# Attention and FFN on one core: the down products scaled by ScalarE and added by GpSimd

## The diff under test

DVE made a tile's output in one operation from PSUM: down products times the row scale `yscale`, plus `x1`. Now, for tiles 0 to 6, ACT at m = 114 scales the products into a new buffer `y_scaled`, and POOL at m = 116 adds `x1` from SBUF. Tile 7 stays on DVE. The bank psG and the scale are released by ACT's operation instead of by the finished output.

```diff
+ACT_Y, POOL_Y = 114, 116
...
+        y_scaled = sb("y_scaled", [P, L])
...
-                    take(BANK_DOWN, s_out, u + 1)
+                    take(BANK_DOWN, *((s_yscaled, u + 1) if u < T - 1 else (s_out, T)))
...
+                u = tile_at(m, ACT_Y)
+                if u is not None and u < T - 1:
+                    act.wait_ge(s_y, u + 1)
+                    act.wait_ge(s_ysc, u + 1)
+                    if u:
+                        act.wait_ge(s_out, u)
+                    act.activation(y_scaled[:, :], banks[BANK_DOWN][:, 0:L], ACT.Copy,
+                                   scale=yscale[:, 0:1]).then_inc(s_yscaled, 1)
...
                 u = tile_at(m, DVE_OUT)
-                if u is not None:
-                    dve.wait_ge(s_y, u + 1)
-                    dve.wait_ge(s_ysc, u + 1)
-                    if u >= 2:
-                        dve.wait_ge(s_st[u % 2], DMA * (u // 2))
+                if u == T - 1:
+                    dve.wait_ge(s_y, T)
+                    dve.wait_ge(s_ysc, T)
+                    dve.wait_ge(s_out, T - 1)
+                    dve.wait_ge(s_st[u % 2], DMA * (u // 2))
                     dve.scalar_tensor_tensor(out=y_sb[:, u % 2, :], in0=banks[BANK_DOWN][:, 0:L], scalar=yscale[:, 0:1],
                                              in1=x1[:, u % 2, :], op0=ALU.mult, op1=ALU.add).then_inc(s_out, 1)
...
-                        pool.wait_ge(s_out, u)
+                        pool.wait_ge(s_yscaled, u)
                     pool.tensor_tensor(h_sig[:, :], h_rec[:, :], cr[:, :], ALU.mult).then_inc(s_hsig, 1)
...
+                u = tile_at(m, POOL_Y)
+                if u is not None and u < T - 1:
+                    pool.wait_ge(s_yscaled, u + 1)
+                    if u >= 2:
+                        pool.wait_ge(s_st[u % 2], DMA * (u // 2))
+                    pool.tensor_tensor(y_sb[:, u % 2, :], y_scaled[:, :], x1[:, u % 2, :], ALU.add).then_inc(s_out, 1)
```

More of the change, by code:

```diff
@@ L260, in build @@
         s_y = sem("down_done")
+        s_yscaled = sem("down_scaled")
         s_out = sem("out_made")
@@ L867, in _ @@
                         dve.wait_ge(s_hq, u)
-                        dve.wait_ge(s_out, u)
+                        dve.wait_ge(s_yscaled, u)
                         dve.tensor_tensor(h_sig[:, :], h_rec[:, :], cr[:, :], ALU.mult).then_inc(s_hsig, 1)
```

## What the kernel has to compute

```python
# x, ctx: (16, 64, 256); 8 heads of 8 channels; the 256 positions are the sequence
x = x + gamma * attention(layernorm(x), ctx, ctx)        # softmax over 256 keys
a = layernorm(x)
h = silu(bit_linear(a, w_gate)) * bit_linear(a, w_up)    # 256 -> 1024, 8-bit rows, ternary weights
h = rms_norm(h, ln_weight)
x = x + bit_linear(h, w_down)                            # 1024 -> 256
```

## The kernel as it stood

| what | value |
|---|---|
| median of 3 runs | 219.4 us (219.31 to 219.97) |
| the profiled execution: time, span | 216.79 us, 215.0 us |
| busy, share of the span: PE, DVE, ACT, POOL | 75%, 69%, 62%, 54% |
| chain that ended last: PE, POOL, DVE, issue, ACT | 33%, 25%, 11%, 11%, 6% |
| mean granted clock of PE | 0.96 |

### One profiled run, no edit

How to read it: one execution, slowest core, us unless ns; L and a number is a source line. 1 busy time by engine, 2 the same in 40 slices (tenths; PEclk the granted TensorE clock), 3 DMA queues, 4 the chain that set the end, 5 groups by cost and what they waited for, 6 DMA issues and landing times.

```text
span 215.0 us, 4298 instructions
## 1 busy us (share of the span) xinstructions
PE 160.3 (75%) x1374; PEld 91.6 (43%) x1382; DVE 147.3 (69%) x282; ACT 134.2 (62%) x270; POOL 115.3 (54%) x290
## 2 busy tenths in 40 slices
PE   0003760996979788989898898989989987962883
PEld 0002230753544445554564555457555643521422
DVE  2302970719575969978987997898899894255282
ACT  3115251538746588688778868867787786961232
POOL 4209264302941558676865877686277267366250
PEclk9999999998879999999999999999999999996589
DMA  5856775598330541263064226316400000000000
GB/s 158 256 105 178 240 135 131 176 325 182 93 76 1 151 99 50 69 152 86 22 155 94 76 71 145 80 36 154 95 0 5 27 3 5 26 0 3 24 0 24
DMA packets 15707, 19.95 MB, mean 93 GB/s; under 512 B 2597, under 2 KB 14005, under 8 KB 14677
## 3 DMA queue, kind: packets, MB, share of 16 engines
q1 hardware_dynamic: 11397, 14.43, 27.9%
q10 hardware_dynamic: 4288, 5.24, 7.9%
HBM read 15.20 MB, written 4.19 MB: 90 GB/s over the span
## 4 chain that ended last, share of the span: by engine, by line
PE 33%; POOL 25%; DMA 11%; DVE 11%; issue 11%; ACT 6%; ACTq 2%; POOLq 1%; DVEq 0%
PE psO L470 7%; PE psA L440 6%; PE psB L454 6%; DMA q_stack<-mt 5%; POOL hw L322 5%; POOL hq L1018 4%; DVE mneg L763 3%; DMA k_stack<-k_scratch 3%; DVE h L853 3%; PE psG L539 3%; PE psG L576 3%; DVE gu L842 2%; ACT th L679 2%; DMA k_scratch<-k_parts 2%; POOL hrms L1001 2%
## 5 line engine op out<-in xcount | busy, mean ns | idle before, releaser
L763 DVE TENSOR_REDUCE mneg<-psA 128x2 f32<-128x512 f32 x128 | 82.1, 679 | 27.1 <-PE psA L440 26.9
L609 ACT ACTIVATE probs<-psB 128x512 f32<-128x512 f32 x128 | 73.0, 596 | 23.0 <-PE psB L454 22.4
L440 PE MATMUL psA<-k_stack,q_stack 72*128 72x256 bf16 x256 | 53.4, 298 | 19.8 <-DMA k_stack<-k_scratch 19.4
L454 PE MATMUL psB<-q_stack,k_stack 75*128 75x256 bf16 x256 | 50.7, 283 | 7.5 <-DMA q_stack<-mt 5.4
L440 PEld LDWEIGHTS psA<-k_stack,q_stack 72*128 72x128 bf16 x256 | 22.7, 104 | 35.8 <-issue 28.0
L470 PE MATMUL psO<-probs,vt 128*32 128x256 f32 x512 | 36.9, 408 | 1.0 <-ACT probs L609 1.0
L454 PEld LDWEIGHTS psB<-q_stack,k_stack 75*128 75x128 bf16 x256 | 23.0, 101 | 20.4 <-ACT probs L609 6.1
L322 POOL TENSOR_TENSOR hw<-h,lnw 128x512 f32<-128x512 f32 x15 | 19.2, 1278 | 20.2 <-DVE h L853 12.1
L470 PEld LDWEIGHTS psO<-probs,vt 128*32 128x32 f32 x512 | 13.9, 114 | 14.7 <-issue 7.7
L842 DVE SCALAR_TENSOR_TENSOR gu<-th,psG 128x512 f32<-128x512 f32 x15 | 10.3, 688 | 9.2 <-ACT th L679 9.2
L679 ACT ACTIVATE th<-psG,tscale 128x512 f32<-128x512 f32 x15 | 10.3, 688 | 6.6 <-PE psG L539 6.6
(11 more groups left out here) (134 smaller groups left out, 249.6 us busy)
## 6 DMA issues: line engine op xcount, KB each, us to landing
k_stack<-k_scratch SPq DMA_DIRECT2D x21, 192.0 KB
q_stack<-q_scratch SPq DMA_DIRECT2D x21, 192.0 KB
q_scratch<-q_parts SPq DMA_DIRECT2D x24, 64.0 KB, 2.6
k_scratch<-k_parts SPq DMA_DIRECT2D x21, 64.0 KB, 2.3
w_sb<-in_L_ffn_w_gate_dram ACTq DMA_DIRECT2D x1, 1024.0 KB, 6.1
w_sb<-in_L_ffn_w_up_dram ACTq DMA_DIRECT2D x1, 1024.0 KB, 6.0
w_sb<-in_L_ffn_w_down_dram ACTq DMA_DIRECT2D x1, 1024.0 KB, 9.3
out_dram<-y_sb SPq DMA_DIRECT2D x8, 128.0 KB, 1.9
```

What stands on the lines that cost most here:

```text
L440: mm = pe.matmul(psA[n % A_BANKS][:, qt * L:(qt + 1) * L], q_stack[0:STACK, t % NBUF, bh, qt * P:(qt + 1) * P], k_stack[0:STACK, t % NBUF, ...
L454: mm = pe.matmul(psB[b % 2][:, lt * L:(lt + 1) * L], k_stack[:, t % NBUF, bh, lt * P:(lt + 1) * P], q_stack[:, t % NBUF, bh, :], start=Tru ...
L609: act.activation(probs[:, b % RING, :], psB[b % 2][:, :], ACT.Exp, scale=SCALE).then_inc(s_exp, 1)
L763: dve.tensor_reduce(mneg[:, k % MBUF, QT * (bh % HALF):QT * (bh % HALF + 1)], psA[n % A_BANKS][:, :].rearrange("p (q l) -> p q l", q=QT), ...
```

## A guess before measuring

The prediction took a loop through PE's fixed order to bound the kernel around the down products: 219.4 + 10 (PE's wait) + 0.6 (psG's release) - 1 (DVE's relief) = 229 us, 8 times in 10 between 225 and 232.

## Measured

Slower: a run takes 8.0% more time than it did.

The changed kernel takes 238.95 us (median of four, 233.96 to 242.69) against 219.69 us (219.31 to 220.41): slower, by a ratio of 1.0801, 95% interval 1.0706 to 1.0897. The two shorter executions took 233.96 and 235.82 us, 6.5% and 7.3% above the median of the kernel before.

The account below looks back on a forecast made before the run.

Parts of the forecast that it names:

- PE's longer wait: At the transpose of the split maxima in tiles 0 to 4: 2.0 us each, 10 us in all.
- the sum: Whole kernel: 219.4 + 10 + 0.6 - 1 = 229 us; slower by over 0.3% given 0.91.
- the later release of psG: Tiles 5 and 6, after the last split: the gate only waits for ACT to release psG, perhaps 0.3 us each.
- The small terms: ACT's scaling 0.38 us, POOL's addition 0.67 us; the gate's wait for psG in tiles 5 and 6, 0.3 us each.
- DVE's relief: Taking 7 x 0.48 us of output work off DVE gives back perhaps 1 us in all.
- strongest way to the other side: Later loop stages absorb PE's wait; only DVE's 3.4 us less work counts: 218.5 us; faster by over 0.3%: 0.05.

## Afterwards

### Why the prediction was wrong

**The outcome has two causes: PE waits for a split that now comes late, and PE's clock falls at that wait.** In the profiled execution of the changed kernel, 25.3 us longer than that of before, the first made 11.0 us and the second 9.8 us in the five tiles concerned (0 to 4 of eight). The forecast had the first and not the second.

**The wait was foreseen, and its size.** POOL's new addition waits for ACT's scaled down products and stands ahead of POOL's split of the scores' row maxima into bf16 parts; PE must transpose these parts before its next gate products. The forecast put PE's longer wait at about 2.0 us in each of tiles 0 to 4, 10 us in all. The trace shows waits of 2.12 to 2.14 us and a transpose that comes 2.18 to 2.22 us later after the down products than before, 11 us in all. The forecast worked this out for tile 3 alone. In tiles 0 to 2 the transpose came 0.78 us later already before, but ACT's scaling comes 0.8 us later there too, so the same 2.2 us resulted; that it carried over was luck. That it is the order was shown by changing only the order: with the addition moved behind the split, at m = 117 instead of 116, the kernel took 220.26 us (ratio 1.0014, 0.9953 to 1.0076) where the change took 238.95 and the kernel before 219.2 to 219.7. And with DVE left to make the output as before, and POOL only made to wait for it ahead of the split, the kernel was slower without any work moved: 222.42 us, ratio 1.013 (1.002 to 1.024); in its profiled execution the five tiles with a split took 2.3 us longer.

**The step that failed is the sum: it had no term for PE's clock.** It took every operation behind the wait at its old length. In the profiled execution the granted clock (a share of full speed, 1.00 being the 2.4 GHz level) fell during the wait in the first three of the five tiles and right behind it in the fourth; behind the first three it was 0.50, the 1.2 GHz level, for the next 5 us, and in all four the gate product took 0.63 us instead of 0.38. PE is what the next tile waits for there, so its slow matmuls went straight into the tile's interval: 4.85 to 5.02 us more where the clock fell in full, and 2.17 us more in the fifth tile, where the wait was the same 2.13 us and the clock stayed at 1.00. The clock's part is 9.8 us in that execution, by what the wait leaves of the five intervals, and, judged by the times, less in the two shorter ones. It was isolated by giving PE nine matmuls to do during the wait: the transpose came as late, the clock stayed at 1.00, and the kernel took 231.41 us (ratio 1.058, 1.0475 to 1.0685) with a spread of 1.7 us instead of 8.7. That is within the range of 225 to 232 us that the sum had led to, and the sum's own terms, as measured, make it: 219.4 us, 11.0 for the wait and 0.8 for the later release of psG are 231.2. The clock took the change out of the range, to a ratio of 1.0801 (1.0706 to 1.0897); its shortest execution took 233.96 us. The trace of the kernel before already held the warning: behind a wait of 1.50 us that ended at 61.00 us, PE's clock fell to 0.50, though behind the one of 1.98 us near 75 us it stayed at 1.00. The first of the two there, and a stretch behind it:

```profile
61.00 0.61 PE L501 MATMUL psG<-ident_h,w_sb 128*128 128x128 f16 x8 [1.50 <-DVE w_sb L776]
...
62.00:63.00 1.00, 1.00 (x11) 0.81 (x8) 0.15 (x2) 1.00 (x2) 0.00 (x0) 0.50 0.51 130
```

The section "HAM oscillation — how this bites in real kernels" of the Trainium skill's page "TensorE: Matmul & The Clock Gate" describes such a loop: in each round the matmuls wait for a transfer long enough for PE's clock to be throttled, and each round starts slow again. This case's trace agrees for the first three tiles (0.50 each) and in part for the fourth (0.66 over 5 us), where PE waits for POOL and not for a transfer; the fifth, at 1.00 behind the same wait, shows that here it does not happen in every round.

**The small terms.** The forecast gave ACT's scaling 0.38 us and POOL's addition 0.67; they took 0.47 and 0.72. The Trainium skill's page "ScalarE: Activation LUTs", section "What ACT_TABLE_LOAD costs", gives 186 ns, 0.833 ns a column and some 93 ns for a scale read per partition, by estimate 492 ns for 256 columns; the trace's 467 ns is near that. In tiles 5 and 6, which have no split behind them, the first gate product waits for ACT's scaling to release psG and starts 0.38 and 0.42 us later after the down products than before, where 0.3 was forecast for each.

**DVE's relief gave back nothing that was measured**, where the forecast gave it 1 us. Its reason, that DVE waits for scores which PE issues behind the same down products, fits the trace: with the addition moved behind the split, DVE works 2.5 us less than before (144.8 against 147.3) and idles 32.5 us instead of 27.1 ahead of the row maxima, and the time is that of before within the noise.

**The forecast's strongest way to the other side**, that later stages absorb the wait, didn't happen: with the clock held up, each of the five intervals grew by 2.13 to 2.17 us, the whole wait.

### What to carry to other kernels

When an operation moves to another engine, look at what stands behind it in that engine's fixed order, and when the operation's inputs come: an idle engine (POOL was 54% busy) can still be the wrong place by one line, and one line down (m = 117 for 116) the same move was free. Where the engine that then waits is TensorE, add the clock to the sum: look in the trace for other waits of that length and what was granted behind them, and give the forecast a wider upper side, since the same wait may or may not cost it. Here the trace of the kernel before had one wait with a fall behind it (1.50 us) and a longer one without (1.98 us), so a full fall in each of the five tiles had to be reckoned with, and so had none at all.

### What the runs showed of the hardware

The fall of PE's granted clock behind a short wait is not settled by the wait's length. Behind two waits of 0.86 us for the split it stayed at 1.00, and later in the same execution it fell with no wait over 0.86 us in the 3 us ahead of it. Behind one of 1.50 us in the kernel before it fell. At waits of 1.43 and 1.44 us it fell in two tiles and stayed up in a third, and waits of 2.23 and 2.53 us in the same execution left it up. A wait of 1.98 us near 75 us, the same in the kernel before and in the changed one, left it up in one profiled execution and dropped it in the other. One full fall, with the clock at 0.50 for 5 us and more, cost 2.6 to 2.8 us in the profiled execution of the change, more than the wait of 2.1 us ahead of it; matmuls that filled five such waits kept the clock at 1.00 behind each. What decides between the two was not tried and stays open.
